# A graph layer with linear attention: query's weights, mixer and first queries in one program

**Trace summary.** One profiled execution on the slowest core, in us unless ns is written; L12 is line 12 of the kernel. 1 busy time (PEld: TensorE's weight loads), 2 busy tenths in 40 slices (PEclk: granted clock), 3 DMA queues, 4 the chain that ended last, 5 costly groups with the idle time before them and its releaser, 6 DMA issues. The chain is left out here.

```text
span 3136.8 us, 41132 instructions
## 1 busy us (share of the span) xinstructions
PE 3047.2 (97%) x14012; PEld 2507.8 (80%) x14012; DVE 2608.3 (83%) x4510; ACT 1164.3 (37%) x1499; POOL 805.1 (26%) x715
## 2 busy tenths in 40 slices
PE   7999999998999999899999999999999999999998
PEld 6888888866888888677778888887888888878886
DVE  6777777766777777698999999999999998788885
ACT  2111111121111111233345456556556644465554
POOL 1256666653666666200000000000000000000000
PEclk9999999999999999999999999999999999999999
DMA  8943333353434444555654344345245424223331
GB/s 307 383 109 63 69 59 59 69 124 74 92 79 99 86 85 94 159 169 168 186 169 127 102 129 120 105 128 162 82 121 149 119 76 120 74 86 105 106 102 53
DMA packets 179090, 374.17 MB, mean 119 GB/s; under 512 B 79802, under 2 KB 81074, under 8 KB 178969
## 3 DMA queue, kind: packets, MB, share of 16 engines
q1 hardware_dynamic: 97704, 287.40, 31.0%
q0 software_dynamic: 74624, 64.77, 11.0%
q10 hardware_dynamic: 6640, 20.45, 1.9%
HBM read 281.68 MB, written 90.81 MB: 119 GB/s over the span
## 5 line engine op out<-in xcount | busy, mean ns | idle before, releaser
L1577 PE MATMUL G_acc<-values,whole_plain 125*125 125x257 f32 x5000 | 1100.7, 382 | 23.5 <-ACT xT_plain L1422 13.1
L1577 PEld LDWEIGHTS G_acc<-values,whole_plain 125*125 125x125 f32 x5000 | 938.9, 189 | 175.5 <-issue 16.7
L374 POOL DMA_INDIRECT counts<-E_twins_now,E_cells_now x392 | 669.5, 1708 | 310.7 <-DMA counts<-E_twins_now,E_cells_now 165.1
L1416 ACT ACTIVATE whole_plain<-whole_plain,G_asrc_slope 125x750 f32<-125x750 f32 (+1 forms) x400 | 377.6, 946 | 427.6 <-DVE whole_plain L1508 427.0
L1508 DVE SCALAR_TENSOR_TENSOR whole_plain<-whole_plain,G_asrc_most 125x750 f32<-125x750 f32 (+1 forms) x400 | 410.7, 1027 | 48.7 <-PE G_acc L1577 47.2
L1388 POOL DMA_DIRECT2D gat<-xT_plain x100 | 53.4, 535 | 1046.3 <-ACT xT_plain L1432 997.0
L267 PE MATMUL Q_q_ps<-whole,xT_space 128*125 128x512 f32 x1200 | 287.4, 398 | 9.2 <-DVE xT_space L295 9.2
L267 PE MATMUL V_v_ps<-whole,xT_space 128*125 128x512 f32 x1200 | 285.0, 399 | 8.2 <-DVE xT_space L295 4.4
L1044 DVE SCALAR_TENSOR_TENSOR N_least<-xT_plain,asrc_all,N_least 125x750 f32<-125x750 bf16 (+1 forms) x292 | 290.5, 995 | 0.0
L267 PE MATMUL K_k_ps<-whole,xT_space 128*125 128x512 f32 x1200 | 286.9, 398 | 3.2 <-PEq L492 3.2
L267 PE MATMUL Q_mix_ps<-Q_mixer,xT_space 128*125 128x512 f32 x1200 | 284.8, 396 | 4.7 <-DVE xT_space L295 4.7
(11 more groups left out here) (193 smaller groups left out, 3186.0 us busy)
## 6 DMA issues: line engine op xcount, KB each, us to landing
whole_plain<-counts SPq DMA_DIRECT2D x222, 328.1 KB
counts<-wo_raw POOLq DMA_DIRECT2D x50, 763.5 KB, 9.6
whole_plain<-counts SPq DMA_DIRECT2D x68, 382.8 KB
xT_whole<-xnT SPq DMA_DIRECT2D x50, 500.0 KB, 4.0
E_row<-edge_keys ACTq DMA_DIRECT2D x26, 512.0 KB
xnT<-xT_whole SPq DMA_DIRECT2D x25, 500.0 KB
V_xT_other<-xnT SPq DMA_DIRECT2D x25, 500.0 KB, 3.9
gat<-xT_plain POOLq DMA_DIRECT2D x100, 125.0 KB, 2.4
```

What stands on the lines that cost most here:

```text
L374: nc.gpsimd.indirect_dma_start(out=counts_cells, out_offset=bass.IndirectOffsetOnAxis(ap=self.cells_now[:, slot, c:c + 1], axis=0), in_=se ...
L1416: nc.scalar.activation(here, here, ACT.Exp, bias=asrc_slope[:, u % H, j:j + 1]).then_inc(exp_ready, 1)
L1577: m = nc.tensor.matmul(acc[0:T, t, 0:CW], weight[:, k % RING, t * T:(t + 1) * T], values[:, u % H, j, :], start=(j == 0), stop=(j == NT - 1))
```

**Starting point.**

- Time, median of 3 (lowest to highest): 3134.04 us (3133.75 to 3139.24)
- The profiled execution's own time: 3138.97 us
- Its span in the profile: 3136.8 us
- PE busy: 3047.2 us, 97%
- VectorE busy: 2608.3 us, 83%
- ScalarE busy: 1164.3 us, 37%
- GpSimd busy: 805.1 us, 26%
- Wo's and Wq's blocks turned (first to last start): 671.4 to 709.2 us
- PE's mean granted clock, 668 to 690, 690 to 713, 713 to 736, 760 to 800 us: 0.83, 0.94, 0.85, 1.00

**Task.**

```python
xn = _layernorm(x)
Q = elu(xn @ Wq.T + bq) + 1        # 16 heads of 64
K = elu(xn @ Wk.T + bk) + 1
V = xn @ Wv.T + bv
KV = einsum('bphd,bphe->bhde', K, V)
out = einsum('bphd,bhde->bphe', Q, KV)
Z = einsum('bphd,bhd->bph', Q, K.sum(axis=1))
mix = (out / (Z[..., None] + 1e-06)).reshape(B, P, D) @ Wo.T + bo
x = x + gnn(xn, edges) + mix
x = x + ffn(_layernorm(x))
```

**Modification.** The two programs become one. All sixteen blocks are turned first. Raw blocks have five places (two more in the part of `xT_space` that later holds qT), and the turned blocks go through the two places of `q_ps`. The first two queries are done half by half, with mixer's products before, between and behind them. The second query's rows are split into the place of qT, so that they need not wait for the first. The mixer's turned Wo lies in the mixer's own low part and in `woT`, which also holds `q` and `ex`; the mixer's products and the later `mix_ps` and `trq` share `mm`. GpSimd's scatter is one call. Cut to its core:

```diff
-    raw = [a["wo_raw"][:, 0, :], a["wo_raw"][:, 1, :], sb("raw", [128, D])[:, :]]
+    raw = [a["wo_raw"][:, 0, :], a["wo_raw"][:, 1, :], sb("raw", [128, D])[:, :], a["xT_plain"][:, 2 * D:3 * D], a["xT_plain"][:, 3 * D:4 * D]]
...
+    woT = mixer_plain, sb("woT", [128, KB // 2, D])
+    q, ex, qk = woT[1][0:T, 0, :], woT[1][0:T, 1, :], k_sum
+    q_ps, mm = ps("q_ps", [128, 2, D]), ps("mm", [128, 2, D])
+    mix_ps, trq = mm[:, 0, :], mm[:, 1, :].rearrange("p (k n) -> p k n", k=KB)
+    weights = SplitWeights(nc, st, "QW", ((a["wo"], woT), (a["wq"], wq)), ident, raw, a["wo_loaded"],
+                           tr=q_ps.rearrange("p r (k n) -> p r k n", k=KB))
...
         @block.sync
+            weights.load(sp, range(2, KB + 2))
+            load_turned(sp, 0)
+            weights.load(sp, range(KB + 2, 2 * KB))
             sp.wait_ge(xT_low, 1)
             load_turned(sp, 1)
+            sp.wait_ge(weights.turned, 2 * KB)
...
         @block.gpsimd
-            edges.scatter(pool, a["counts_cells"], BATCHES_K + BATCHES_P, BATCHES_K + BATCHES_P + BATCHES_Q)
+            edges.scatter(pool, a["counts_cells"], BATCHES_K, 2 * UNITS)
...
         @block.scalar
+            weights.take_high(act, range(KB + 4))
             act.wait_ge(xn_loaded, 16)
             high(nc, xT[:, 0, :, :], xT_whole[:, :, :]).then_inc(xT_high, 1)
-            act.wait_ge(q_done, 1)
+            weights.take_high(act, range(KB + 4, 2 * KB))
+            mixer_highs(0, 1)
+            act.wait_ge(weights.turned, 2 * KB)
             act.wait_ge(xn_loaded, 32)
-            high(nc, xT[:, 0, :, :], xT_whole[:, :, :]).then_inc(xT_high, 1)
+            high(nc, qT[:, 0, :, :], xT_whole[:, :, :]).then_inc(xT_high, 1)
+            mixer_highs(2, 3, 4, 5)
             def body(g, n):
...
+                if not fixed(g, 1):
+                    mixer_highs(6, 7)
                 if fixed(g, 0, NT - 3):
-                    act.wait_ge(q_done, g + 2)
+                    if fixed(g, 1):
+                        act.wait_ge(q_done, g + 2)
...
         @block.vector
-            ahead_of_tiles(chain)
+            weights.take_low(dve, range(2, KB + 4))
             dve.wait_ge(xT_high, 1)
             low(nc, xT[:, 1, :, :], xT_whole[:, :, :], xT[:, 0, :, :]).then_inc(xT_low, 1)
+            weights.take_low(dve, range(KB + 4, 2 * KB))
+            mixer_lows(0, 1)
+            dve.wait_ge(xT_high, 2)
+            low(nc, qT[:, 1, :, :], xT_whole[:, :, :], qT[:, 0, :, :]).then_inc(xT_low, 1)
             edges.prepare(dve, chain, FIRST - 1)
             ahead_of_tiles(chain)
-            dve.wait_ge(xT_high, 2)
-            low(nc, xT[:, 1, :, :], xT_whole[:, :, :], xT[:, 0, :, :]).then_inc(xT_low, 1)
+            mixer_lows(2, 3, 4, 5)
             dve.wait_ge(rows_loaded, 32)
...
+                if not fixed(g, 1):
+                    mixer_lows(6, 7)
...
         @block.tensor
+            def first_query(g, rows, between):
+                pe.wait_ge(xT_low, g + 1)
+                for half in range(2):
+                    cols = slice(half * 512, (half + 1) * 512)
+                    last = product(nc, q_ps[0:T, g, cols], lambda s, b: rows[:, s, b, 0:T], lambda m, b: wq[:, half, m, b, :], KB)
+                    if half == 0:
+                        mixers(*between)
+                last.then_inc(q_done, 1)
...
-            query(0, 0)
-            query(1, 1)
+            weights.turn(pe, range(2))
...
+            weights.turn(pe, range(2, 2 * KB))
...
+            mixers(0, 1)
+            pe.wait_ge(weights.low_ready, 2 * KB)
+            pe.wait_ge(weights.high_ready, 2 * KB)
+            first_query(0, xT, (2, 3))
+            mixers(4, 5)
+            first_query(1, qT, (6, 7))
+            pe.wait_ge(mixer_low, KB)
```

More of the change, by code:

```diff
@@ L34 @@
 NCH = UNITS * CPU
-BATCHES_K, BATCHES_P, BATCHES_Q = 47, 3, 48
+BATCHES_K = 47
 UNITS_K = NT
@@ L85 @@
 assert NT * T == N and NCH * CH >= E and UNITS == UNITS_K + 1 + NT - 2
-assert BATCHES_K + BATCHES_P + BATCHES_Q == 2 * UNITS and sum(GROUPS) == NT
+assert BATCHES_K < 2 * UNITS_K and sum(GROUPS) == NT
 assert E + 1 < 2 ** 16 and CNT >= N * (N + 1) and N * N + BATCH * CH <= CNT < 2 ** 24 and BATCH * CH < AGAIN
@@ L142, in gps_layer @@
             wo_raw = first.enter_context(nc.sbuf_tensor("wo_raw", [128, 2, D], F32))
-            wo_loaded = [first.enter_context(nc.semaphore(f"wo_loaded{i}")) for i in range(3)]
+            wo_loaded = [first.enter_context(nc.semaphore(f"wo_loaded{i}")) for i in range(5)]
             with ExitStack() as st:
@@ L400, with __init__ @@
 class SplitWeights:
-    def __init__(self, nc, st, tag, todo, ident, raw, raw_loaded=None, places=2):
+    def __init__(self, nc, st, tag, todo, ident, raw, raw_loaded=None, places=2, tr=None):
         sb, ps, sem = allocators(nc, st, tag)
         self.nc, self.ident, self.raw, self.ring = nc, ident, raw, len(raw)
-        self.tr, self.places = ps("tr", [128, places, KB, 128]), places
+        self.tr, self.places = ps("tr", [128, places, KB, 128]) if tr is None else tr, places
         self.raw_loaded = raw_loaded or [sem(f"raw_loaded{i}") for i in range(self.ring)]
@@ L435, in take_high @@
             if isinstance(place, tuple):
-                self.nc.scalar.activation(place[0][:, :, o * 128:(o + 1) * 128], self.tr[:, r % self.places, 0:KB // 2, :],
+                self.nc.scalar.activation(place[0][:, o // 4, 1, KB // 2:KB, cols], self.tr[:, r % self.places, 0:KB // 2, :],
                                           ACT.Copy).then_inc(self.high_ready, 1)
@@ L711, in linear_attention @@
     wq, xT, qT, xT_whole = a["whole"], a["xT"][:, 0, :, :, :], a["xT"][:, 1, :, :, :], a["xT_whole"]
+    with ExitStack() as plain:
+        mixer_plain = plain.enter_context(nc.sbuf_tensor("Q_mixer_plain", [128, 2, 2, KB, 512], F32))
     mixer = sb("mixer", [128, 2, 2, KB, 512], F32R)
-    raw = [a["wo_raw"][:, 0, :], a["wo_raw"][:, 1, :], sb("raw", [128, D])[:, :]]
-    bq_row, bo_row, xin = (place[0:T] for place in raw)
+    raw = [a["wo_raw"][:, 0, :], a["wo_raw"][:, 1, :], sb("raw", [128, D])[:, :], a["xT_plain"][:, 2 * D:3 * D], a["xT_plain"][:, 3 * D:4 * D]]
@@ L715, in linear_attention @@
+    bq_row, bo_row, xin = (place[0:T] for place in raw[0:3])
     ks_row = sb("ks_row", [T, D])
+    woT = mixer_plain, sb("woT", [128, KB // 2, D])
+    ones, kv_pairs = sb("ones", [T, T]), sb("kv_pairs", [128, KB, 128])
+    q, ex, qk = woT[1][0:T, 0, :], woT[1][0:T, 1, :], k_sum
+    z, rz = sb("z", [T, MH]), sb("rz", [T, MH])
+    q_ps, mm = ps("q_ps", [128, 2, D]), ps("mm", [128, 2, D])
+    mix_ps, trq = mm[:, 0, :], mm[:, 1, :].rearrange("p (k n) -> p k n", k=KB)
+    weights = SplitWeights(nc, st, "QW", ((a["wo"], woT), (a["wq"], wq)), ident, raw, a["wo_loaded"],
+                           tr=q_ps.rearrange("p r (k n) -> p r k n", k=KB))
@@ L717, in linear_attention @@
     xn_loaded, rows_loaded = sem("xn_loaded"), sem("rows_loaded")
+    ones_ready, pairs_cleared = sem("ones_ready"), sem("pairs_cleared")
+    evens_placed, odds_placed = sem("evens_placed"), sem("odds_placed")
+    ks_done, ks_copied, mm_done = sem("ks_done"), sem("ks_copied"), sem("mm_done")
+    mixer_high, mixer_low = sem("mixer_high"), sem("mixer_low")
     def load_turned(sp, g):
         sp.dma_start(xT_whole[:, :, :].rearrange("p k t -> p (k t)"), rows_of(a["xnT_dram"], g, 128)).then_inc(xn_loaded, 16)
[L723 to L793, removed]
@@ L796, in linear_attention @@
[L796 to L799, removed]
     xT_high, xT_low = sem("xT_high"), sem("xT_low")
@@ L847, in _, with mixer_highs @@
         def _(pool):
-            edges.scatter(pool, a["counts_cells"], BATCHES_K + BATCHES_P, BATCHES_K + BATCHES_P + BATCHES_Q)
+            edges.scatter(pool, a["counts_cells"], BATCHES_K, 2 * UNITS)
         @block.scalar
         def _(act):
+            def mixer_highs(*which):
+                for j in which:
+                    act.wait_ge(mm_done, j + 1)
+                    high(nc, mixer[:, :, 0, j, :], in_halves(mm[:, j % 2, :])).then_inc(mixer_high, 1)
+            weights.take_high(act, range(KB + 4))
             act.wait_ge(xn_loaded, 16)
             high(nc, xT[:, 0, :, :], xT_whole[:, :, :]).then_inc(xT_high, 1)
-            act.wait_ge(q_done, 1)
+            weights.take_high(act, range(KB + 4, 2 * KB))
+            mixer_highs(0, 1)
+            act.wait_ge(weights.turned, 2 * KB)
             act.wait_ge(xn_loaded, 32)
-            high(nc, xT[:, 0, :, :], xT_whole[:, :, :]).then_inc(xT_high, 1)
+            high(nc, qT[:, 0, :, :], xT_whole[:, :, :]).then_inc(xT_high, 1)
+            mixer_highs(2, 3, 4, 5)
             def body(g, n):
@@ L879, in _, with mixer_lows @@
         def _(dve):
+            def mixer_lows(*which):
+                for j in which:
+                    dve.wait_ge(mixer_high, j + 1)
+                    low(nc, mixer[:, :, 1, j, :], in_halves(mm[:, j % 2, :]), mixer[:, :, 0, j, :]).then_inc(mixer_low, 1)
```

(39 more changed lines are left out.)

**Outcome.** Change in run time: -0.24%.

The kernel after took 3129.95 us (median of 7, 3125.11 to 3135.12) against 3137.82 us before (7 runs, 3133.75 to 3141.92): the ratio is 0.9976, with a 95% interval of 0.9966 to 0.9986, so 4.4 to 10.7 us came off. The profiled execution took 3130.98 us, its span is 3129.2 us.

The account below looks back on a forecast made before the run. TensorE, busy nearly without a gap, was taken to bound the kernel. Stretch terms 13, 15, 15, 23 and 1 us gave 67 us against 74.4, so about 7 us off: 3127 us, within 3122 to 3133 us.

Parts of the forecast that it names:

- The border and the gaps of the first queries: After the mixer's last products: first query waits until 716.40 and runs 13.13 us, later gaps 2.4 and 2.5 us; change takes these.
- The wait for the third xT: Before the third query product: with a low clock at the mixer's first products, no more than half a microsecond allowed.
- Wo with five places, 13 us instead of 18.1: Start of the stretch: turning Wo's eight blocks plus key sums, much of it waiting for raw blocks, falls to 13 us.
- Wq turned alone, 15 us: After Wo: Wq's eight blocks, paced by turning and splits at about 1.75 us each, with one xT splitting, take 15 us.
- The mixer's products 15 us and two queries 23 us: Later in the stretch: eight mixer products of 1.88 us, 15 us; two queries of 11.45 us, 23 us.
- Whatever TensorE reaches earlier should arrive at the end almost whole: Behind the stretch: TensorE is busy nearly without a gap, so about 7 us should come off the kernel, 0.22%.
- The strongest way to slower: Loads no faster, Wq's turning waits (18 us), clock falls, VectorE's edge unit delays mixer splits: about 3140 us; slower, chance 0.09.

**Why the prediction was right, and which of its steps missed.**

The forecast was 3127 us, 7 us off, faster by over 0.2% the likeliest; measured were 3129.95 us and a ratio of 0.9976 (0.9966 to 0.9986), 7.5 us off. The time came 3 us higher than forecast because it was counted down from 3134.04 us, the median of three runs before, and seven runs gave 3137.82. The interval lies on both sides of the 0.2% line. That the difference was met so closely is in part luck: the change saved more on its stretch than forecast, and a part of that didn't reach the end.

**The main cause.** On the stretch from the first turning of Wo's blocks to the third query product, TensorE waits for 7 us less. The stretch took 74.4 us before in the first profile and 63.35 us after (63.0 in a second profile); TensorE was idle for 14.0 us of it before and 6.7 us after. The 9.2 us of waits ahead of the first three queries went whole, the waits at Wo's blocks fell from 4.0 to 1.4 us, and those at Wq's turnings, now done alone, grew from 0.8 to 5.3 us. The other 3.8 us went because the same matmuls ran at a higher clock, 0.97 granted in the mean instead of 0.89. The 7 us of waiting is the part that repeats: in a pair of kernels with four scatter batches moved 7.2 us of waiting and 1.1 us of slow running went, in a pair with eight batches left out 6.4 and 2.9 us.

Two parts of the change bring this about. With the programs joined but only three raw places the stretch took 67.9 us: joining saves 6.5 us against the first profile before, and 3.4 to 3.9 us against the 71.3 and 71.8 us of the kernel before in the two pairs just named. The two further places save 4.55 us. This division is read from the stretch of single profiles. The times agree with it but don't prove it: in the same rounds five places alone came to 0.9984 of before (0.9971 to 0.9997), joining alone to 0.9987 (0.9974 to 1.0) and both to 0.9978 (0.9964 to 0.9992). What joining consists of, above all one program and a place of its own for the second query's rows, was not tried apart.

Inside the joining is a loss: with Wq's blocks turned between the mixer's products again and the first two queries whole, in the otherwise unchanged kernel after, Wq, mixer and queries took 45.2 us instead of 51.8 us, the stretch 57.97 us, and the time came to 0.994 of before (0.9919 to 0.996). So the change would be worth 6.6 us more on the stretch had it kept the overlap. That kernel's time lies 10.8 us below that of the kernel after in the same rounds; in its profile 3.1 us of this is the end of the query loop, told below.

**The border and the gaps of the first queries (right).** From the end of the mixer's products to the third query it took 34.6 us before, with waits of 5.22, 2.36 and 1.60 us and a slow first query. After, the two queries' halves and one turning of q take 24.7 us with no wait. The wait for the third xT, for which half a microsecond was left, didn't come.

**Wo with five places, 13 us instead of 18.1 (mis-read and too small a gain).** The 18.1 us up to the mixer's first product held Wq's first block as well, which is the first of these rows before:

```profile
687.73 1.97 PE L427 MATMUL QW_tr<-ident,Q_raw 128*128 128x128 f32 x8 [0.79 <-DVE QP_woT L447]
...
692.87 1.04 PE L427 MATMUL QW_tr<-ident,wo_raw 128*128 128x128 f32 x8
```

Wo's eight blocks and the key sums alone took 16.35 us (671.38 to 687.73), and 11.55 us after. The direction was right: from 674 to 693 us the DMA moved 399 GB/s after and 252 GB/s before.

**Wq turned alone, 15 us (right in size, only partly for its reason).** It took 14.95 us, and 13.5 to 14.9 us in three further profiles of the kernel after (two of them with scatter batches moved or left out). The prediction counted on the splits alone as its pace, but the rows also name raw blocks behind waits of 1.46, 0.80 and 0.53 us, and the last two turnings ran slowly, 1.94 and 1.84 us instead of 1.07.

**The mixer's products 15 us and two queries 23 us (mis-sized).** Together 36.06 us. A row's duration, 1.88 us for one mixer product, reaches into the next row; start to start, two products in a row take 3.03 us, about 1.5 us each. The eight take 12.1 us, the four halves of queries 5.99 us each, 23.9 us. These two terms, which were 2 us too long, Wo's 1.5 us and the reserve of half a microsecond that wasn't needed make the forecast stretch of 67 to 67.5 us 4 us too long.

**"Whatever TensorE reaches earlier should arrive at the end almost whole" (not quite).** In the first pair of profiles the stretch lost 11.06 us and the span 7.6 us; 0.5 us stood ahead of the stretch and is chance. Of the rest, 1.5 us came back at the query loop's last mixer product, behind an equal wait, first before, then after:

```profile
1298.20 11.44 PE L267 MATMUL Q_mix_ps<-Q_mixer,xT_space 128*125 128x512 f32 x48 [2.33 <-DVE xT_space L295]
```

```profile
1287.63 12.98 PE L267 MATMUL Q_mm<-Q_mixer,xT_space 128*125 128x512 f32 x48 [2.33 <-DVE xT_space L295]
```

This came back in each of four profiles of the kernel after (two of them with scatter batches moved or left out) and in none of four of the kernel before (two of them so changed, one with five raw places): there the product ahead of the last runs slowly, as it does after, and the last doesn't. In the kernel after with three raw places only the last of the two ran slowly, and with Wq's blocks between the mixer's products neither did, in one profile each. So it seems to hang on the order of the work; what ties it to that wasn't tried. Another 1.6 us came back in the feed-forward, most of it where the second tile's twelve products took 4.46 us instead of 3.05; that is chance, as both lengths occur in profiles of either kernel (4.47 us before with four scatter batches moved).

Also, 74.4 us was a long stretch for the kernel before: with scatter batches moved or left out it took 71.8 and 71.3 us, against 63.4 and 62.0 us after. About 2.5 us of it is the clock: from 687.73 to 692.87 Wq's first turning and the first mixer product took 5.14 us at a granted clock of 0.51, and 2.65 us in those two. So two errors of opposite sign met, a stretch that saved more than forecast (8.4, 9.3 and 11.1 us in three pairs) and a part of it that didn't arrive. GpSimd's scatter, suspected of holding up the borders between programs, isn't shown to take a share: with it out of the way (8 of 98 batches left out in both kernels) the two differ by 9.2 us, which lies within the 4.4 to 10.7 us of the ordinary pair, and the kernel before got no faster (ratio 0.9997, 0.9988 to 1.0006).

**The strongest way to slower (did not happen).** The fear was that loads come no faster, that Wq's turning waits for them, and that VectorE's work on edges delays the mixer's splits. With five places loads did come faster, Wq took 15 and not 18 us, and the mixer's splits behind the edge unit held nothing up: TensorE's rows from the first mixer product to the third query product have no waits, at a granted clock of 1.00.

**What to carry to other kernels.**

When two programs are joined, look at what their order had overlapped: here the waits that went were worth more than the overlap that was undone, but the overlap was still 6.6 us, and keeping both was possible. Count a new sequence by the distance from start to start of equal rows, not by their durations, and check that a phase of the old timeline ends where its last row of that kind does. Before a buffer is added for loads, compare the DMA's GB/s in the stretch with the highest that it reaches elsewhere: the profile before had 252 GB/s here and 383 GB/s in the second of its 40 slices, which left room for the 399 GB/s that five places gave.

**What the runs showed of the hardware.**

**Loads.** With three places for blocks of 512 KB the DMA moved 252 GB/s between 674 and 693 us (295 GB/s in the joined program with three places, 673 to 692 us), with five 399 GB/s, and its engines were 90% busy or more in every slice. The Trainium skill, "DMA: Bandwidth & Descriptors", section "Specifications", states a fabric ceiling of 435 GB/s and an HBM limit of about 358 GB/s for each core. The measured 399 GB/s lies under the first and above the second, so for this kernel, which runs on one core, the measurement decides against the second.

**The clock at equal waits.** Behind the same wait of 2.33 us, the last two mixer products of the query loop took 11.44 us each or about 13 us: in ten profiles of the two kernels and their variants none was slow once, one five times, both four times, and these four were all of the kernel after with its five places and its order. The slow rows are a clock at its lower level for a part of the product (the granted clock was 0.89 from 1290 to 1300 us in the first profile after, within the second of the two, and 1.00 from 1298 to 1310 us before, where it was fast). The Trainium skill, "TensorE: Matmul & The Clock Gate", section "Part 1: The HAM clock gate", states that the gate's watch runs free of the kernel, so that the same program meets it at different points from run to run. The feed-forward's second tile agrees, 3.05 us in one profile of the kernel after and 4.46 us in another; the query loop's end, alike in four of four, does not show it.

**A border can wait for GpSimd's scatter.** With four batches of the scatter moved behind the border ahead of the stretch, the border behind the query loop held TensorE 15.1 and 15.6 us instead of 3.8, and opened 13 to 14 us after GpSimd's last scatter; with the last eight batches left out it held it 3.85 us again. So moving work across a border moved the wait to the next. The border ahead of the stretch opened 4.9 us after GpSimd's last scatter in two of the first six profiles and held TensorE 10.9 and 6.9 us instead of 1.8; that the scatter was the cause there too is likely, but not shown.
